# A fourth couple of embedding fields looked up by matmuls, a bank of its own for the second looked-up couple, and a longer reduction lag

## What was changed

Couple 4 (fields 15 and 21, by the new order of the fields) is looked up by matmuls as well: its two tables are loaded into `z` tiles 2 and 3, its eight steps stand before groups 5 to 8, and two steps stand before each of groups 1 to 8. Eight gathers and one turn fall away. Couple 2 is looked up in the bank `z_sum`, and couple 1 is turned in `turned`. ScalarE copies couples 0 and 1 ahead of the weight chunk that stood before each. The weight chunks 0 and 1 load right behind tables 2 and 3. The product ring has six slots in place of four, and each reduction comes two groups later; two reductions are left for the end.

```diff
--- before.py
+++ after.py
@@ -21,11 +21,11 @@
 HOT_ROWS = 1000
 HOT_STEPS = 8
 HOT_PADDED = P * HOT_STEPS
-HOT_COUPLES = [0, 2, 3]
+HOT_COUPLES = [0, 2, 3, 4]
 GATHERED = [m for m in range(COUPLES) if m not in HOT_COUPLES]
 HOT_PLACES = [2 * m + f for m in HOT_COUPLES for f in (0, 1)]
 HOT_FIELDS = len(HOT_PLACES)
-HOT_CHOICE = [0, 1, 4, 6, 7, 13]
+HOT_CHOICE = [0, 1, 4, 6, 7, 13, 15, 21]
 FIELD_AT = [f for f in range(FIELDS) if f not in HOT_CHOICE]
 for _place, _field in zip(HOT_PLACES, HOT_CHOICE):
     FIELD_AT.insert(_place, _field)
@@ -36,7 +36,9 @@
 SPLIT_RING = 7
 CHUNK_LEAD = 14
 
-PRODUCT_RING = 4
+PRODUCT_RING = 6
+
+REDUCE_LAG = 5
 PROJECT_RING = 3
 GATHER_RING = 4
 FACTOR_RING = 4
@@ -47,14 +49,14 @@
 
 
 STEPS_BEFORE_TURN = HOT_STEPS + 2
-STEPS_BEFORE = {0: 16, 1: 18, 2: 20, 3: 24}
+STEPS_BEFORE = {g: 16 + 2 * g for g in range(9)}
 
 
 TURN_AT = {m: 1 if m < 10 else -3 for m in GATHERED if m >= 2}
 LOW_AT = {m: 2 if m < 10 else -1 for m in GATHERED if m >= 2}
 
-TURN_AT.update({2: -1, 3: 0})
-LOW_AT.update({2: 1, 3: 1})
+TURN_AT.update({2: -1, 3: 0, 4: 1})
+LOW_AT.update({2: 1, 3: 1, 4: 2})
 
 
 def pair_index(i, j):
@@ -190,6 +192,7 @@
         hot_id = hot_numbers[:].bitcast(int32)
         w2_halves = w2_sb[:].rearrange("p (h k) n -> p h (k n)", h=2)
         hot_table = [w1_sb[:, h, :] for h in range(4)] + [w2_halves[:, h, :] for h in (0, 1)]
+        hot_table += [z[:, t, :] for t in range(2, Z_TILES)]
         hot_one = [t[:, COUPLES - HOT_STEPS :, :] for t in (e_hi, e_lo)]
 
         projected = pb("projected", [P, PROJECT_RING, 2, BATCH])
@@ -255,7 +258,7 @@
 
         def bank_of(m):
 
-            return z_sum if m == 1 else turned
+            return z_sum if m == HOT_COUPLES[1] else turned
 
         def lo_ready(c):
             by_gpsimd = c in GPSIMD_CHUNKS
@@ -305,11 +308,13 @@
             for h in (0, 1):
                 sp.wait_ge(hot_loaded[h], 16)
                 sp.wait_ge(hot_ids_loaded[h], 16)
-            for h in range(2, HOT_FIELDS):
+            for h in (2, 3):
                 load_hot(h)
-                if h % 2 == 1:
-                    load_weights(h // 2 - 1)
-            for c in range(HOT_FIELDS // 2 - 1, N_CHUNKS):
+            for c in (0, 1):
+                load_weights(c)
+            for h in range(4, HOT_FIELDS):
+                load_hot(h)
+            for c in range(2, N_CHUNKS):
                 load_weights(c)
                 if c == 13:
                     load_mlp()
@@ -348,7 +353,9 @@
             for n, m in enumerate(GATHERED):
                 if n >= GATHER_RING:
                     pool.wait_ge(turn_done, GATHERED[n - GATHER_RING] + 1)
-                if n == 4:
+                if n == 6:
+
+                    pool.wait_ge(hot_used, HOT_STEPS * len(HOT_COUPLES))
                     pool.memset(z[:, Z_TILES - 1, :], 0.0).then_inc(z_cleared, 1)
                     pool.wait_ge(z_cleared, 1)
                 for f in (0, 1):
@@ -427,11 +434,10 @@
                 act.wait_ge(hot_ids_loaded[h], 16)
             for h in range(2, HOT_FIELDS):
                 load_hot_ids(h)
-            split_weights_hi(0)
-            split_weights_hi(1)
             for m in (0, 1):
                 split_hi(m)
                 copy_factor(m)
+                split_weights_hi(m)
             copy_odd(0)
             for g in range(N_GROUPS):
                 for m in TURNED_AT[g]:
@@ -442,7 +448,7 @@
                 for c in CHUNK_AT[g]:
                     split_weights_hi(c)
                 for t in range(Z_TILES - 1):
-                    if g == 2 * (Z_TILE_STEPS * (t + 1) - 1) + 3:
+                    if g == 2 * (Z_TILE_STEPS * (t + 1) - 1) + REDUCE_LAG:
                         copy_z(t)
             act.wait_ge(mlp_loaded, 16 * MLP_LOADS)
             split_mlp_hi(w1_hi, w1_sb[:], 3)
@@ -519,18 +525,20 @@
             make_hot_numbers(1)
             make_hot_ones(1)
             make_hot_numbers(2)
+            make_hot_numbers(3)
             split_lo(0)
             split_weights_lo(0)
             split_lo(1)
             split_weights_lo(1)
-            made = HOT_STEPS // 2
-            make_hot_ones(2, range(made))
+            made = 2 * HOT_STEPS + 2
+            make_hot_ones(2, range(2))
             for g in range(N_GROUPS):
                 for m in LOWERED_AT[g]:
                     split_lo(m)
                 multiply(g)
-                if made < HOT_STEPS:
-                    make_hot_ones(2, range(made, made + 2))
+                if made < HOT_STEPS * len(HOT_COUPLES):
+                    q, s = divmod(made, HOT_STEPS)
+                    make_hot_ones(q, range(s, s + 2))
                     made += 2
                 for c in CHUNK_AT[g]:
                     if c not in GPSIMD_CHUNKS:
@@ -576,7 +584,7 @@
         def _(pe):
             def take_bank(m):
 
-                old = {0: None, 1: None, 2: 0}.get(m, m - 1)
+                old = {0: None, 1: 0, 2: None, 3: 1}.get(m, m - 1)
                 if old is not None:
                     pe.wait_ge(factor_made, old + 1)
                     pe.wait_ge(e_hi_made, old + 1)
@@ -640,8 +648,8 @@
                 t, step = divmod(batch, Z_TILE_STEPS)
                 pe.wait_ge(multiply_done, 2 * batch + 2)
                 if batch == 0:
-                    pe.wait_ge(factor_made, 2)
-                    pe.wait_ge(e_hi_made, 2)
+                    pe.wait_ge(factor_made, HOT_COUPLES[1] + 1)
+                    pe.wait_ge(e_hi_made, HOT_COUPLES[1] + 1)
                 if step == 0 and t >= 1:
                     pe.wait_ge(z_copied, t)
                 end = step == Z_TILE_STEPS - 1 or batch == BATCHES - 1
@@ -698,12 +706,13 @@
                     if m in GATHERED:
                         turn(m)
                 project(g)
-                if g % 2 == 1 and g >= 3:
-                    reduce((g - 3) // 2)
+                if g % 2 == 1 and g >= REDUCE_LAG:
+                    reduce((g - REDUCE_LAG) // 2)
 
             pe.wait_ge(mlp_lo_made, 2 + Z_TILES - 1)
             add_to_h1(0, range(Z_TILES - 1))
-            reduce(BATCHES - 1)
+            for batch in range((N_GROUPS - REDUCE_LAG + 1) // 2, BATCHES):
+                reduce(batch)
             add_to_h1(1, range(Z_TILES - 1))
             pe.wait_ge(last_z_lo_made, 1)
             add_to_h1(0, [Z_TILES - 1])
```

## The program it belongs to

```python
# ids: (512, 32); 32 tables of 1000 to 125000 rows x 64, float32
e = stack([tbl_f[ids[:, f]] for f in range(32)], axis=1)      # (512, 32, 64)
p, q = e[:, ids_x, :], e[:, ids_y, :]                         # the 496 pairs of fields
z = einsum("bpj,bpj->bp", einsum("bpi,pij->bpj", p, w), q)    # w: (496, 64, 64)
h = concatenate([z, dense_ctx], axis=1)                       # (512, 512)
h = maximum(h @ W_top1 + b_top1, 0.0)                         # 512 -> 512
h = maximum(h @ W_top2 + b_top2, 0.0)                         # 512 -> 256
y = h @ W_top3                                                # 256 -> 1
```

## Baseline

| | |
|---|---|
| time, median of 3 runs | 235.59 us (235.44 to 235.92) |
| the profiled execution | 236.8 us, span 235.2 us |
| TensorE (PE) busy | 222.2 us, 94% |
| VectorE (DVE) busy | 191.1 us, 81% |
| GpSimd (POOL) busy | 135.1 us, 57% |
| ScalarE (ACT) busy | 66.1 us, 28% |

### Its profile

One profiled execution on the slowest core, in us unless ns is written; L12 is line 12 of the kernel. 1 busy time (PEld: TensorE's weight loads), 2 busy tenths in 40 slices (PEclk: granted clock), 3 DMA queues, 4 the chain that ended last, 5 costly groups with the idle time before them and its releaser, 6 DMA issues.

```text
span 235.2 us, 4194 instructions
## 1 busy us (share of the span) xinstructions
PE 222.2 (94%) x1512; PEld 107.8 (46%) x1512; DVE 191.1 (81%) x197; ACT 66.1 (28%) x110; POOL 135.1 (57%) x133
## 2 busy tenths in 40 slices
PE   7975999998999999999999999999999999999995
PEld 7611333344444444445444454444454444545781
DVE  0977569678998989899999989899889989894632
ACT  0212640723425212432071050270202155301221
POOL 3777777777777777777038658888214022950000
PEclk9996899999999999999999999999999999999999
DMA  5595224232192222232213212222000000000000
GB/s 181 161 374 183 75 54 112 67 72 72 34 340 72 70 72 67 71 73 67 61 47 100 67 53 67 56 47 62 37 0 3 0 3 0 1 3 0 3 0 0
DMA packets 10437, 16.63 MB, mean 71 GB/s; under 512 B 2849, under 2 KB 2977, under 8 KB 10290
## 3 DMA queue, kind: packets, MB, share of 16 engines
q1 hardware_dynamic: 6226, 11.38, 15.4%
q0 software_dynamic: 3328, 3.41, 6.8%
q10 hardware_dynamic: 864, 1.57, 2.2%
HBM read 16.36 MB, written 0.00 MB: 70 GB/s over the span
## 4 chain that ended last, share of the span: by engine, by line
PE 70%; DVE 12%; issue 7%; DMA 6%; ACT 2%; SPq 1%; DVEq 0%
PE projected L631 32%; PE z_sum L650 20%; DVE product L512 9%; PE turned L601 7%; PE projected L662 6%; DMA w_raw<-in_weights 4%; PE turned L588 2%; DMA w_sb<-in_tbl 2%; DVE e_lo L494 2%; PE turned L662 1%; DVE w_lo L484 1%; SPq L275 1%; PE z_sum L720 1%; ACT w_hi L379 1%; ACT e_hi L394 0%
## 5 line engine op out<-in xcount | busy, mean ns | idle before, releaser
L512 DVE TENSOR_TENSOR product<-projected,factors 128x1024 f32<-128x1024 f32 x124 | 145.8, 1216 | 18.7 <-PE projected L631 13.2
L357 POOL DMA_INDIRECT rows<-in_tbl,ids_sb x104 | 105.2, 1011 | 33.2 <-issue 29.7
L650 PE MATMUL z_sum<-product,selector 128*32 128x512 f32 x496 | 66.1, 605 | 3.3 <-DVE product L512 2.9
L631 PE MATMUL projected<-e_hi,w_hi 64*128 64x512 f32 x248 | 56.9, 454 | 0.9 <-PE turned L601 0.7
L631 PE MATMUL projected<-e_lo,w_hi 64*128 64x512 f32 x248 | 49.4, 391 | 0.0
L631 PE MATMUL projected<-e_hi,w_lo 64*128 64x512 f32 x248 | 49.3, 391 | 0.0
L631 PEld LDWEIGHTS projected<-e_hi,w_hi 64*128 64x128 f32 x248 | 23.5, 183 | 55.2 <-issue 48.2
L343 POOL TENSOR_TENSOR w_lo<-w_raw,w_hi 128x512 fp32r<-128x512 f32 x13 | 17.2, 1331 | 31.9 <-ACT w_hi L379 31.8
L390 ACT ACTIVATE factors<-turned 128x512 f32<-128x512 f32 x15 | 9.0, 597 | 89.4 <-PE turned L588 79.3
L631 PEld LDWEIGHTS projected<-e_lo,w_hi 64*128 64x128 f32 x248 | 23.6, 184 | 5.2
L631 PEld LDWEIGHTS projected<-e_hi,w_lo 64*128 64x128 f32 x248 | 23.7, 185 | 2.1
(11 more groups left out here) (51 smaller groups left out, 111.7 us busy)
## 6 DMA issues: line engine op xcount, KB each, us to landing
w_raw<-in_weights SPq DMA_DIRECT2D x31, 256.0 KB, 2.8
rows<-in_tbl,ids_sb POOLq DMA_INDIRECT x104
hot_numbers<-in_hot_ids ACTq DMA_DIRECT2D x6, 256.0 KB, 6.0
w_sb<-in_tbl SPq DMA_DIRECT2D x6, 256.0 KB, 5.6
w_sb<-in_w SPq DMA_DIRECT2D x1, 1024.0 KB
w_sb<-in_w SPq DMA_DIRECT2D x1, 512.0 KB
ids_sb<-in_ids SPq DMA_DIRECT2D x1, 64.0 KB, 3.5
z<-in_dense SPq DMA_DIRECT2D x4, 8.0 KB
```

The source lines that it names most:

```text
L357: nc.gpsimd.indirect_dma_start(rows_of(m)[:, b, f * EMBED : (f + 1) * EMBED], None, tables[field], bass.IndirectOffsetOnAxis(ap=ids_sb[:, ...
L512: nc.vector.tensor_tensor(product[:, g % PRODUCT_RING, :, :], projected[:, g % PROJECT_RING, :, :], factor, ALU.mult).then_inc(multiply_do ...
L631: last = nc.tensor.matmul(projected[:, g % PROJECT_RING, bank, :], w[half, c % SPLIT_RING, col : col + P], e[half, GROUPS[g][f][0] // 2, : ...
L650: last = nc.tensor.matmul(z_sum[32 * quadrant : 32 * quadrant + 32, :], selector[:, step, :], product[:, tile // 2 % PRODUCT_RING, tile % ...
```

## Measured

New time over old: 1.0152, so slower.

| | before | after |
|---|---|---|
| time, median of 4 runs | 235.56 us (235.44 to 235.92) | 239.53 us (238.78 to 241.39) |
| ratio, 95% interval | | 1.0152 (1.0108 to 1.0196): slower by 3.6 us, by 4.0 us between the medians |
| the profiled execution | 236.8 us, span 235.2 us | 239.0 us, span 237.2 us |

The one before ran at a mean granted TensorE clock of 0.985, the one after at 1.000, so a comparison of the two traces flatters the change by some of this. The traces are compared stage by stage, and the size of the loss is taken from the ratio.

The account below looks back on a forecast made before the run. Up to group 8 the start was taken to bound the kernel, with TensorE behind it almost always busy and VectorE close. The sum was 235.6 - 0.5 (start against couple 4) - 1.5 (lag) = 233.6 us, between 231.2 and 236.6.

Parts of the forecast that it names:

- the 6.5 us of the start: Before group 0: couple 2's look-ups run through from 16 us and end near 24 instead of 30.8, worth about 6.5 us.
- the price of couple 4's look-up: Between groups 0 and 8: eight steps cost TensorE 8 x 0.86 = 6.9 us, less 0.6 us of transposes.
- its sum used -0.5: Up to group 8: the earlier start against couple 4's steps comes out near even, at -0.5 us.
- the way to a slower time: Loading start: extra 1 MB makes couple 1's rows and couple 4's numbers 2 to 3 us late; 237.5 us, slower 0.20.
- the 49.7 of the forecast's terms: Start of group 8: forecast in words at 49 to 50 us, after the turn at 49.3, one reduction still owed.
- both engines are full and little of it would hide: Groups 0 to 8: TensorE and VectorE full, each look-up waits for a comparison behind a product, so little hides.
- VectorE's 6 us: Couple 4's look-up on VectorE: eight comparisons of 0.75 and a conversion, about 6 us.
- The lag: After group 8: six product buffers and a lag of five groups remove most TensorE idling at reductions, 1.5 us.
- the reduction left for the end: At the end: the owed reduction falls into the h1 matmuls and costs nothing.

## Afterwards

### Why the prediction was wrong

The forecast was 233.6 us, faster; measured were 239.5 us, 1.5% slower than before (interval 1.1 to 2.0%). The main cause is couple 4's look-up by matmuls. With everything else of the change kept and couple 4 gathered again, the kernel took 232.05 us, 1.9% faster than before; so looking it up costs about 8 us (1.0152 less 0.9807, times 235.6). Executions at a mean granted clock of 1.000 say the same: 238.8 and 239.0 us with the look-up, 230.5 and 231.3 us with couple 4 gathered. With its comparisons and seven of its eight matmul steps both left out, but its tables and numbers still loaded, the kernel took 230.3 us. The cost is work on TensorE and VectorE and the waits between them, not the loads.

Two steps of the forecast failed. One is that with a bank of its own couple 2's look-up would run through from 16 us and that the 6.5 us of the start would reach the end; the bank and the order of the start gained 2.7 us. The other is the price of couple 4's look-up, put at TensorE's steps alone, 6.3 us net; it cost 8.1 us. The forecast had the two nearly equal (they give -0.2 us, and its sum used -0.5), and they came out 5.4 us apart.

**The start, forecast to come 6.5 us earlier: it came 4.3.** The look-ups were to run through from 16 us. The wait for couple 0's bank did go, but it had hidden another: the last gather of couple 1's rows is issued at 14.8 us and lands at 20.5, and TensorE waited 2.1 us for it at the turn, which is nearly the whole of what was missing. The late rows were named only as the way to a slower time, tied to the extra megabyte; with that megabyte gone the turn still began at 20.8 us. With the turn put three steps later, group 0 started 2.5 us earlier still. Nor did all of the 4.3 us reach group 8. With couple 4 gathered, group 8 started at 48.3 us, by an estimate at 46.8 without a spell at half clock, 3.1 us before the 49.9 of the kernel before. Work had now to wait for VectorE: before groups 3 and 4 TensorE waited 0.4 and 0.3 us for comparisons of couple 3, before group 5 1.3 us for its low part, while the reduction that the lag puts off saved 1.0.

**The Trainium skill on these rows.** The Trainium skill, page "DMA: Bandwidth & Descriptors", section "Anatomy of one DMA — SWDGE (gpsimd) path", gives 2.0 us plus bytes over 436 GB/s for one DMA from GpSimd; an estimate by it for a gather of 128 rows of 256 bytes is 2.1 us. This trace differs: the last gather of couple 1's rows took 5.7 us, begun in the stretch from 10 to 20 us in which the DMA engines were busy throughout (the share is 1.02 there), and the median of all 96 gathers is 2.7 us; the measurement decides.

**Couple 4's steps, forecast at 6.3 us net and group 8 at 49 to 50 us: it came at 54.3.** The price of a step was read from an unbroken run of steps, 0.86 us. Between two groups a pair of steps takes 1.86 us (the first matmul of the pair before group 6 at 45.37, group 6 at 47.23), with another 0.4 us before the group behind the couple's last step. The first pair also waited 1.5 us for a comparison. Seven steps at 1.86 a pair make 6.5 us, the wait and the 0.4 us make 8.4, and leaving out both parts moved group 8 by 8.1. Against couple 4 gathered, whose own wait of 1.3 us the first step fills, group 8 came 7.5 us later (54.3 against the estimated 46.8). So of the 4.6 us by which group 8 missed the 49.7 of the forecast's terms, 1.2 come from couple 4 and 3.4 from the start.

**Where the wait of 1.5 us comes from.** It is not that VectorE was full. VectorE works through its program in order, and couple 4's first comparison stands in it behind the product of group 3. That product needs couple 3's factors, which ScalarE copied at 38.88 us, after couple 3's last step; the change had moved that step behind group 3. VectorE stood idle for 1.49 us before the product, and TensorE then waited for the comparison behind it:

```profile
38.88 0.60 ACT L397 ACTIVATE factors<-turned 128x512 f32<-128x512 f32 x1 [9.61 <-PEq L620]
...
39.57 1.22 DVE L518 TENSOR_TENSOR product<-projected,factors 128x1024 f32<-128x1024 f32 x1 [1.49 <-ACT factors L397]
...
40.71 0.74 DVE L482 TENSOR_SCALAR e_hi<-hot_numbers,row_number 128x1024 fp32r<-128x1024 f32 x1
```

No run put the comparison ahead of that product, so what this order alone costs is not shown. The kernel without the comparisons, in which the wait is gone, gives a bound: there group 8 came 1.4 us earlier.

**That both engines are full and little of it would hide: half right.** The sum added nothing for VectorE's 6 us. The comparisons alone left out gave 1.4 us at group 8, seven matmul steps alone left out gave 3.4 us, both together 8.1 us. After the first removal TensorE was busy 9.90 us of the 10 from 40 to 50 us, after the second VectorE 10.00 of 10: each time the other part set the pace. Added to a kernel that has neither, the comparisons cost 4.7 us, the steps 6.7 and both 8.1. So the bill is the larger part and 1.4 us more, and no removal on one side alone gives much of it back. Full from the outset was TensorE only: between groups 0 and 8 of the kernel before it was busy 18.1 us of 18.8, VectorE 14.5; in the same groups of the changed kernel they were busy 24.5 and 21.5 us of 27.5.

**What it replaced was cheap.** Couple 4's turn took 0.6 us of TensorE, and in the trace before, no wait for rows stood in front of it. The eight gathers taken away were on GpSimd, on which nothing waited there. So the change bought 0.6 us and freed an engine that was off the path.

**The lag, forecast at 1.5 us: 1.9 us measured.** The kernel before with the lag alone took 234.42 us, ratio 0.992. From group 8 to the end every kernel with the lag needed 182.9 to 183.3 us, the kernel before 185.3, although one reduction more was owed at group 8. This term was right in size. That the reduction left for the end costs nothing holds only in that it costs no more there than elsewhere: from the first matmul of the MLP to the end the kernel before took 22.6 us, with the lag alone 23.4, with the whole change 23.3.

**The sum as measured,** from the ratios 0.9921, 0.9807 and 1.0152: lag -1.9 us, bank and order of the start -2.7 us, couple 4 +8.1 us. That they give +3.6 us is no check, since the terms are differences of these ratios. The traces give a check: group 8 4.35 us later and 2.4 us less behind it are 2.0 us of span, and the profiled executions lie 1.2 us above and 0.5 us below the medians, together 3.7 us, against 3.6 by the ratio and 4.0 by the medians. Part of the 2.7 us is clock. At 0.993 the kernel with the lag alone took 233.5 us and the one with couple 4 gathered 232.8 and 233.2; only the latter had executions at 1.000, of 230.5 and 231.3 us.

The Trainium skill, page "FP8 and Floating Point Precision", section "TensorE Precision Notes", says that a true FP32 matmul takes four passes through the array. The traces come near: in float32 a look-up step of 512 columns (two matmuls side by side) begins 0.86 us after the one before, in the rounded format a pass of a projection (also two side by side) 0.23 us after, 3.7 times less.

### What to carry to other kernels

Before work is moved from a gathering engine to the matmuls, look whether anything waits for the gather: here nothing did, and the matmuls landed on an engine busy 18.1 of the 18.8 us in which they had to fit. Where one wait is removed, ask what landed during it; the next input may arrive only microseconds later, and independent steps can be placed in front of it. When work is added to an engine that goes through its program in order, look what it stands behind: here the comparison that the next matmul needed stood behind a product that waited for something else. A step's price is read where it will stand, between other matmuls, and two parts that share a stretch must be removed together before their cost is known.

### What the runs showed of the hardware that was not expected

Short waits of TensorE and the granted clock went with the spread of the times. The granted clock fell to half, the 1.2 GHz of its two levels, behind a wait of 1.47 us for a comparison in the kernel with the later turn (two steps took 1.98 and 1.87 us for 1.08 and 1.06), while the same wait of 1.47 us in the profiled execution of the whole change brought no fall. With couple 4 gathered the clock fell behind a wait of 1.32 us before group 5. Without couple 4's comparisons, and so without the wait of 1.47 us, eight of nine executions were at a mean granted clock of 0.999 or 1.000. The four timed executions of the whole change split likewise: 238.8 and 239.0 us at a mean granted clock of 1.000, 240.1 and 241.4 us at 0.993. With couple 4 gathered it was 230.5 and 231.3 us at 1.000, 232.8 and 233.2 us at 0.993. The kernel before never reached 1.000 in the 29 executions that ran beside the experiments; 0.993 went with 235.3 to 236.4 us and 0.985 to 0.986 with 236.3 to 237.1 us.
